# Mixture-of-experts tail of a transformer layer: where the next expert's rows are transposed, and where the second list is made

## The edit

On TensorE, the 16 steps of the second list (expert 1) stand before and between the four transposes of expert 0, as 8, 4 and 4, and not among expert 0's first product; there only the list of expert 2 remains, one step per block. The first transpose of the next expert stands between the two products, and the other three after row blocks 0, 1 and 2 of the second product. On GpSimd the gathers of expert 1 stand ahead of its two roundings.

```diff
@@ pe_moe
     for i in range(4):
+        for t in ((*range(8),), (*range(8, 12),), (*range(12, 16),), ())[i]:
+            pe_list(g, T, 1, t)
         pe_gx(g, T, 0, i)
...
             mm.then_inc(g.pe_f1.sem, g.pe_f1.up(e, m))
-            if e == 0:
-                for t in (2 * m, 2 * m + 1):
-                    pe_list(g, T, 1 + t // 16, t % 16)
-            elif e + 2 < E:
+            if e + 2 < E:
                 pe_list(g, T, e + 2, m)
+        if e + 1 < E:
+            pe_gx(g, T, e + 1, 0)
         for tm in range(4):
...
             mm.then_inc(g.pe_f2.sem, g.pe_f2.up(e, tm))
-            if e + 1 < E:
-                pe_gx(g, T, e + 1, tm)
+            if e + 1 < E and tm < 3:
+                pe_gx(g, T, e + 1, tm + 1)
@@ pool_moe
     load_w1(g, P, 5)
+    pool_gather(g, P, 1)
     for x in (6, 7):
         pool_first(g, P, x)
-    pool_gather(g, P, 1)
```

## What the kernel has to compute

```python
x = _layernorm(x + attention(x))
probs = softmax(einsum('bsd,ed->bse', x, choice_w))
G, I = top_k(swapaxes(probs, -1, -2), k)            # k = 512
x_in = take_along_axis(x[:, None], I[..., None], axis=2)
h = silu(einsum('bekd,edf->bekf', x_in, w1))        # 1024 -> 2048
x_mlp = einsum('bekf,efd->bekd', h, w2)             # 2048 -> 1024
out = zeros_like(x).at[b_idx, I].add(G[..., None] * x_mlp)
x = _layernorm(x + out)
```

## Baseline

| | |
|---|---|
| time, median of 3 runs | 1126.85 us |
| lowest of the 3 | 1125.56 us |
| span of the profiled execution | 1126.6 us |
| TensorE matmuls busy | 976.1 us (87%) |
| VectorE / ScalarE / GpSimd busy | 503.8 / 529.0 / 314.7 us |
| chain that ended last: TensorE, DMA, issue | 64%, 17%, 6% |

### One profiled run, no edit

The page is one execution under the profiler, slowest core; times in us unless marked ns, Lnnn a source line. Parts: engine busy times, 40 slices in busy tenths (PEclk is TensorE's granted clock), DMA queues, the critical chain, the costliest instruction groups (busy, mean ns, idle before and its releaser), DMA issues.

```text
span 1126.6 us, 20991 instructions; the slowest of 8 cores (1103.9 to 1126.6 us)
## 1 busy us (share of the span) xinstructions
PE 976.1 (87%) x6351; PEld 524.2 (47%) x6471; DVE 503.8 (45%) x1186; ACT 529.0 (47%) x877; POOL 314.7 (28%) x419
## 2 busy tenths in 40 slices
PE   3988979899989999989702899999999999999981
PEld 1455545556555656545402344444444444444430
DVE  3456656667666667776657222120202020202362
ACT  2566657666656766778844312222221212131351
POOL 1123334444544432222101232031303021231134
PEclk9999999999999999999955899999999999999996
DMA  9986988976887775336785999999898989893894
GB/s 249 170 158 138 158 179 168 180 178 151 155 183 168 156 160 138 123 124 235 250 291 216 276 163 208 218 213 213 172 227 159 231 153 240 145 296 94 291 347 163
DMA packets 48602, 217.95 MB, mean 193 GB/s; under 512 B 6133, under 2 KB 6133, under 8 KB 39152
## 3 DMA queue, kind: packets, MB, share of 16 engines
q0 software_dynamic: 23728, 101.46, 50.8%
q1 hardware_dynamic: 24768, 115.15, 29.5%
HBM read 219.50 MB, written 67.11 MB: 254 GB/s over the span
## 4 chain that ended last, share of the span: by engine, by line
PE 64%; DMA 17%; issue 6%; DVE 5%; POOL 3%; ACT 3%; SPq 1%; DVEq 0%; POOLq 0%; ACTq 0%; another core or an unknown queue 0%
PE ps L1390 17%; PE ps L1414 17%; PE ps L516 9%; DMA w<-AR 6%; DMA AR<-w 5%; PE ps L561 3%; PE ps L1026 3%; DMA AR<-accd 2%; PE ps L593 2%; PE ps L796 1%; PE ps L786 1%; DMA AR<-wkT 1%; PE ps L1336 1%; DMA AR<-hsT 1%; DVE AR L1232 1%
## 5 line engine op out<-in xcount | busy, mean ns | idle before, releaser
L1390 PE MATMUL ps<-AR 128*128 128x512 bf16 x1000 | 226.4, 382 | 13.0 <-ACT AR L1488 11.6
L1414 PE MATMUL ps<-AR 128*128 128x512 bf16 x969 | 216.6, 379 | 1.2
L516 PE MATMUL ps<-AR 128*128 128x512 bf16 x753 | 180.2, 382 | 1.3 <-issue 0.4
L1390 PEld LDWEIGHTS ps<-AR 128*128 128x128 bf16 x1024 | 93.3, 98 | 121.3 <-issue 15.8
L1524 ACT ACTIVATE AR<-ps 128x512 bf16<-128x512 f32 x128 | 76.1, 597 | 155.5 <-PE ps L1390 153.2
L1414 PEld LDWEIGHTS ps<-AR 128*128 128x128 bf16 x992 | 95.7, 98 | 111.3
L1488 ACT ACTIVATE AR<-ps 128x1024 bf16<-128x1024 bf16 x32 | 32.7, 1023 | 188.7 <-PE ps L1336 188.5
L516 PEld LDWEIGHTS ps<-AR 128*128 128x128 bf16 x768 | 71.8, 98 | 72.8 <-issue 2.8
L1454 DVE TENSOR_SCALAR AR<-ps,gcol 128x512 f32<-128x512 f32 x48 | 33.8, 746 | 144.7 <-PE ps L1414 144.7
L1567 POOL DMA_INDIRECT accd<-AR,idxc x24 | 38.1, 1586 | 152.6 <-DVE AR L1454 104.0
L550 DVE CAST AR<-ps 128x512 bf16<-128x512 f32 x96 | 65.8, 686 | 30.6 <-PE ps L516 30.3
(11 more groups left out here) (184 smaller groups left out, 1511.8 us busy)
## 6 DMA issues: line engine op xcount, KB each, us to landing
AR<-w POOLq DMA_DIRECT2D x56, 512.0 KB, 7.4
w<-AR SPq DMA_DIRECT2D x56, 512.0 KB, 4.2
AR<-w POOLq DMA_DIRECT2D x28, 1024.0 KB, 19.4
AR<-w SPq DMA_DIRECT2D x28, 1024.0 KB
AR<-w SPq DMA_DIRECT2D x8, 2048.0 KB, 16.0
AR<-hs SPq DMA_DIRECT2D x16, 512.0 KB, 4.9
accd<-AR SPq DMA_DIRECT2D x16, 512.0 KB, 3.4
AR<-accd SPq DMA_DIRECT2D x16, 512.0 KB, 11.1
```

Source lines behind the costliest of these rows:

```text
L516: mm = T.matmul(ps[:, 0:512], w[:, kk, 128 * (i % 2):128 * (i % 2 + 1)], g.hs_fm[b][:, 512 * kk:512 * (kk + 1)], start=(kk == 0), stop=(kk ...
L1390: mm = T.matmul(ps[:, 0:512], w1[:, kk, 128 * (m % 4):128 * (m % 4 + 1)], xe[:, KTOP * kk:KTOP * (kk + 1)], start=(kk == 0), stop=(kk == 7))
L1414: mm = T.matmul(pss[nh][:, 0:512], g.h_fm[kk][:, 128 * tm:128 * (tm + 1)], w2[:, kk % 4, 512 * nh:512 * (nh + 1)], start=(kk == 0), stop=( ...
```

## Forecast, written ahead of the run

TensorE was taken to bound the kernel from 624 us on. Seams 8.3 us plus expert 0's stop 3.5 us, minus 1.4 us delay at the start, gave about 10.4 us gained: 1116.5 us, range 1108 to 1126.

## Measured

The kernel now needs 1.0% less time.

The kernel after takes 1118.32 us (median of 20 runs) beside 1128.07 us for the kernel before (20 runs on the same chips). The ratio is 0.9896 with a 95% interval of 0.9881 to 0.9911: of 1128 us, 11.7 us are gone (10.0 to 13.4). The medians include runs in which the cores of one die were slowed; the ratio leaves those out, and so differs a little from the medians' own difference of 9.8 us.

A forecast was written before the change was run, and what follows sets the result against it.

The forecast's parts named there:

- the one that was named first: Seam between experts: TensorE's 1.35 us wait for ScalarE's copy of the last transposes closes; about 8.3 us off the end.
- The seams: Between one expert's last transposes and the next expert's product: 1.4 us idle each closes, about 8.3 us gained over six.
- only six of the seven seams count: Six seams lie ahead of 1040.37 us, where the chain leaves TensorE for the last sums and row transfers.
- The stop in expert 0: Expert 0's first product: the 2.19 us stop for the second list and 1.4 us in eight slow matmuls go; 3.5 us gained.
- The delay at the start: Expert 0's first transposes: eight lists now stand between them, where they ran without a break; 1.4 us lost.
- The strongest way to the other side: Later experts' seams: transfers fall behind, rows arrive late, TensorE waits some 4 us per seam; about 1150 us, held unlikely.

The follow-up runs named there:

- the seams alone: Kernel before with only the next expert's transposes moved a quarter of the second product earlier; lists, gathers and roundings as before: 1121.65 us beside 1127.97, ratio 0.9953.

## Afterwards

### Why the prediction was right

The forecast was 1116.5 us, 10.4 below the 1126.85 then known; measured are 1118.32 us and a ratio of 0.9896, 11.7 of 1128 us. The main cause of the gain is the one that was named first: before, TensorE ended an expert with the transposes of the next one's last rows and then stood for 1.35 us while ScalarE copied them out; now it goes from product to product without a gap. With this alone moved, the kernel took 1121.65 us beside 1127.97 (5.3 us by the ratio). With only the second list and the gathers moved it took 1122.87 us (3.5 us by the ratio). The parts were read from the right places, but no term was exact:

**The seams, forecast as 8.3 us over six: 6.6 us in the two traces.** The wait of ScalarE's copy vanished wholly, from 9.8 us of idle time to none. But an expert became only 1.10 us shorter (58.97 to 57.87), not 1.4, at each of the five seams behind the first one. The step that failed is the pricing of a closed wait at its full length, as if nothing else had used it. While TensorE stood, VectorE emptied the accumulators of the last row block and made the first one-hot tiles of the next list. With the wait gone, the list's first step comes before its tile. With each list step put one block later, an expert took 57.44 us on all cores: the new wait costs 0.43 us per expert. Without it a closed seam is worth 1.53 us, somewhat more than the forecast's 1.4, since the first eight matmuls behind the gap had also taken 1.89 us and not 1.73. A smaller cost was left out: expert 7's last transposes, 0.45 us, now come ahead of expert 6's last row block, and so on the path to the end, where before they came behind it. That only six of the seven seams count was right: the last part, from the end of expert 6's second product on, hangs on VectorE and transfers and stayed at some 85 us (86.2 and 85.1 on the slowest cores).

**The stop in expert 0, forecast as 3.5 us: 4.6 us on the slowest cores.** The first product went from 34.25 to 29.64 us between the slowest core before and the slowest after. The forecast counted TensorE's wait of 2.19 us and 1.4 us in the eight matmuls behind it. The rest is the late list step itself (0.3 us), 0.5 us in the next eight matmuls, and 0.3 us because 16 list steps fewer ride among the other blocks (1.75 instead of 1.78 us a block). The cause of the stop was not the list's length but a collision. VectorE's small sum of two columns, 0.17 us by itself, took 3.05 us because it began during one of GpSimd's 3.60 us roundings; the next list's tiles waited for it, then TensorE. The timeline of core 4, kernel before:

```profile
639.28 3.60 POOL L1508 CAST AR<-AR 128x4096 bf16<-128x4096 f32 x1 [21.47 <-DMA AR<-w]
...
639.84 3.05 DVE L1322 TENSOR_TENSOR gcol<-lsb 128x4 f32<-128x4 f32 x1
```

On each of the eight cores of that profile this sum began during a rounding and ended within 0.02 us of the rounding's end; how long it took (0.27 to 3.05 us) went by how much of the rounding was left. Core 5 of the kernel before tells this apart from a list that is merely late: there the rounding ended soon after the sum began, the sum took 0.37 us, and TensorE did not stop. Its timeline:

```profile
627.61 3.60 POOL L1508 CAST AR<-AR 128x4096 bf16<-128x4096 f32 x1 [17.77 <-DMA AR<-w]
...
630.86 0.37 DVE L1322 TENSOR_TENSOR gcol<-lsb 128x4 f32<-128x4 f32 x1
```

So the term is one of single cores: in the profile before, cores 2, 4 and 6 stood for 1.7 to 2.2 us in these lists, the other five for 0 to 0.4. It counts because the slowest of eight cores gives the time. With the second list moved, and the gathers early or late, no core stood there any more. On core 4 the stop also cost the matmuls behind it. The granted clock was 1.00 before the stop and 0.63 in the 3.1 us after it, a mix of the full 2.4 GHz and the half level, and the eight matmuls took 3.12 instead of 1.74 us (windows of the kernel before, core 4, 635.4 to 639.2 and 643.3 to 646.4 us: length, PE, PEld, DVE, ACT, POOL busy, clock, DMA share, GB/s):

```profile
635.40:639.20 3.80, 3.80 (x24) 1.79 (x23) 0.00 (x0) 1.19 (x2) 0.00 (x0) 1.00 1.04 239
...
643.30:646.40 3.10, 3.10 (x10) 1.19 (x11) 1.30 (x8) 0.00 (x0) 0.87 (x1) 0.63 0.97 410
```

The Trainium skill, page "TensorE: Matmul & The Clock Gate" (Part 1), has the same two levels and gives the lower to an idle engine. The traces of single cores agree only in part. On core 6, after a stop of 1.71 us, the clock fell too (0.68 over the next 2.6 us); on core 2, after one of 2.02 us, it stayed at 1.00 over the next 3.1 us. So not every stop of this length costs the matmuls behind it.

**The delay at the start, forecast as 1.4 us: none.** From the first one-hot tile to expert 0's first product it took 17.93 us before and 17.44 after. The step that failed took it that list steps between the first transposes would delay them. But the four chunks are gathered by transfers issued 1.3 us apart and land as far apart: on the slowest core after, at 613.2, 614.5, 615.7 and 616.5 us, each transposed 0.2 to 0.4 us later. Four list steps, 0.3 us, fit into a pause, and about half of the first eight ran while TensorE waited for the first chunk anyway.

**The strongest way to the other side, late rows and 4 us per seam, did not come about.** In the kernel after, no transposes of a later expert wait. The nearest is expert 2, whose first rows land at 704.8 us and are used at 706.6 on the slowest core. It was not an empty worry: with the seams moved but the gathers of expert 1 left behind GpSimd's roundings, one core of eight waited 3.6 us for those rows, once. With only these gathers put back in the kernel after, the longest wait was 2.3 us and the time 1117.11 us (ratio 0.9926, 0.9895 to 0.9958), which these runs cannot tell from the whole change.

The errors point both ways (seams 1.7 us too high, stop 1.1 too low, and at the start 0.5 us gained where 1.4 were to be lost), and in the sum they nearly cancel: the mechanism was foreseen, but that the total came so close is in part luck.

### What to carry to other kernels

When a wait is closed, ask what another engine did in it: here a quarter of each seam came back as a wait for a tile that VectorE had made during the old one, and moving the first consumer by one block takes it away again. If the slowest of several cores gives the time, look for stops that hit only some cores; here it came from two engines meeting, and taking the work out of the meeting place ended it. Work put between steps that are paced by arriving data cost nothing here, as it fitted between two arrivals; compare landings, not busy times, before pricing it.

### What was not expected of the hardware

A GpSimd conversion in on-chip memory held up VectorE instructions until its end: the same 128x4 sum took 0.17 us free, and 3.05 and 3.03 us when it began during a rounding of 3.60 us. Not every instruction is held: with the seams alone, on core 7, VectorE's copy of the list's result out of the accumulators ran at 634.79 us in its usual 0.17 us, within a rounding that lasted from 634.48 to 638.08. In the kernel after, a one-hot step shares this fate, without harm, since eight tiles are made ahead (timeline, start us, us):

```profile
635.04 3.60 POOL L1509 CAST AR<-AR 128x4096 bf16<-128x4096 f32 x1 [11.73 <-DMA AR<-w]
635.05 3.64 DVE L1312 TENSOR_SCALAR AR<-c_s,posm 128x128 bf16<-128x128 f16 x1 [1.50 <-PE ps L1199]
```

The Trainium skill, page "SBUF — State Buffer" (section "SBUF: two separate sides"), describes a port pair that GpSimd and VectorE share as an exclusive lock, under which the loser waits for the whole instruction. The trace agrees: the held instructions end with the rounding (642.89 and 642.88 us on core 4 before, 638.69 and 638.64 in the lines above).

The other surprise is the gathers: four of 128 rows each took 4.2 us from issue to landing when issued late, and 28.6 us when issued right behind two weight loads on the same queue, while other weight loads were under way. No run separates the place in the queue from the other loads.
